# Sums of the rectified channels: from fp16 column products on TensorE to a running fp32 total on GpSimd

## The diff under test

The two products with ones leave the chunk. GpSimd adds both parts of chunks 0 to 29 to `acc`, 128 x 512 fp32, each as soon as VectorE has stored the low part of the chunk. After the last chunk TensorE multiplies a fp32 matrix of ones by `acc`, and then sums the last two chunks as before. GpSimd clears `acc` for the next image when that sum is done.

```diff
--- before.py
+++ after.py
@@ -168,6 +168,7 @@
         relu_hi = sb("relu_hi", [P, NCH])
         xsum = sb("xsum", [P, KH])
         gap = sb("gap", [P, KH])
+        acc = sb("acc", [P, CHUNK])
         hid_raw = sb("hid_raw", [P, HID // P])
         hid = sb("hid", [P, HID // P])
         zc = sb("zc", [P, 1])
@@ -232,12 +233,13 @@
         oh_in = [sem(f"oh_in{i}") for i in range(2)]
         ms_done, hist_done = sem("ms_done"), sem("hist_done")
         fcw_in = sem("fcw_in")
-        hsum = sem("hsum")
+        hsum, summed = sem("hsum"), sem("summed")
         l_pe, l_act, l_dve = sem("l_pe"), sem("l_act"), sem("l_dve")
         e_out, e_in = sem("e_out"), [sem(f"e_in{i}") for i in range(2)]
         mix_ready = sem("mix_ready")
         passed = {e: sem("passed_" + e) for e in ("sp", "pool", "act", "dve", "pe")}
-        SETUP = 16
+        SETUP = 17
+        SUMS = NCH - 2
         CX, C2, CV, CS = XSLOTS, 2, 2, 2
 
         XI = 16 * XQ // XSLOTS
@@ -467,11 +469,30 @@
         def _(pool):
             PL = nc.gpsimd
             pool.sem_inc(glo_done, C2)
+            pool.sem_inc(summed, 1)
             for i in range(2):
                 PL.memset(side[i][:, :], 0.0).then_inc(setup, 1)
                 PL.memset(ends[i][:, :], 0.0).then_inc(setup, 1)
+            PL.memset(acc[:, :], 0.0).then_inc(setup, 1)
             pool.wait_ge(setup, SETUP)
             pool.sem_inc(passed["pool"], 1)
+
+            def sum_chunk(n, j, s):
+
+                done = n * (2 * SUMS + 1) + j * 8 + 2 * s
+                pool.wait_ge(lo_done, n * NCH + j * 4 + (s + 1 + C2))
+                total = acc[:, :].rearrange("p (t b c) -> p t b c", t=4, b=NCB)
+                for h in range(2):
+                    pool.wait_ge(summed, done + (1 + h))
+                    pool.sem_inc(passed["pool"], 1)
+                    PL.tensor_tensor(total, total, hT_tiles(h, j * 2 + s // 2, s % 2), ALU.add).then_inc(summed, 1)
+
+            def phase_a(n):
+                with pool.Fori(0, J4 - 1) as j:
+                    for s in range(4):
+                        sum_chunk(n, j, s)
+                for s in range(2):
+                    sum_chunk(n, J4 - 1, s)
 
             def copy_columns(to, rows, i):
                 for x in range(PAD):
@@ -500,6 +521,9 @@
                 pool.sem_inc(passed["pool"], 1)
                 for i in range(2):
                     load_ends(i, i)
+                pool.wait_ge(hsum, n + 1)
+                pool.sem_inc(passed["pool"], 1)
+                PL.memset(acc[:, :], 0.0).then_inc(summed, 1)
                 with pool.Fori(0, NCB // 2 - 1) as jj:
                     for i in range(2):
                         pool.wait_ge(conv_ready, n * P + jj * (2 * CB) + ((i + 1) * CB + CY))
@@ -513,6 +537,7 @@
                         PL.tensor_tensor(glo[s % 2], gl[s], gh[s % 2], ALU.subtract).then_inc(glo_done, 1)
 
             with pool.Fori(0, B) as n:
+                phase_a(n)
                 phase_c(n)
                 phase_d(n)
 
@@ -1165,9 +1190,6 @@
                                   skip_group_check=True)
                 mm.then_inc(ha_ready, 1)
                 pe.wait_ge(lo_done, n * NCH + jj * 8 + (i + 1))
-                if jj * 8 + i >= 2:
-                    relu_sum(jj * 8 + i - 2)
-
                 T.matmul(ps[2 + g][:, :], ones16[0:BL + 1, :], bias_hl[:, :], start=True, stop=False, skip_group_check=True)
                 for r in range(ROWS):
                     for h in range(KH):
@@ -1179,7 +1201,7 @@
 
             def relu_sum(c):
                 for h in range(2):
-                    mm = T.matmul(ps[5][:, :], ones16[:, :], hT_tiles(h, c // 2, c % 2), start=(c == 0 and h == 0),
+                    mm = T.matmul(ps[5][:, :], ones16[:, :], hT_tiles(h, c // 2, c % 2), start=False,
                                   stop=(c == NCH - 1 and h == 1), skip_group_check=True)
                 return mm
 
@@ -1203,6 +1225,9 @@
                 pe.wait_ge(ha_out, n * NCH + (NCH + C2))
                 pe.wait_ge(lo_done, n * NCH + (NCH + C2))
                 pe.sem_inc(passed["pe"], 1)
+                pe.wait_ge(summed, n * (2 * SUMS + 1) + (2 * SUMS + 1))
+                pe.sem_inc(passed["pe"], 1)
+                T.matmul(ps[5][:, :], ones[:, :], acc[:, :], start=True, stop=False, skip_group_check=True)
                 relu_sum(NCH - 2)
                 relu_sum(NCH - 1).then_inc(hsum, 1)
```

## The program it belongs to

```python
h = jnp.einsum('bchw,oc->bohw', x, pw1_w) + pw1_b[None, :, None, None]
gap = h.mean(axis=(2, 3))
hid = jax.nn.relu(gap @ fc1_w.T + fc1_b)
scores = jax.nn.sigmoid(hid @ fc2_w.T + fc2_b)
_, idx = jax.lax.top_k(scores, k)
...
h = jax.nn.relu(h)
gap2 = h.mean(axis=(2, 3))
offsets = jnp.tanh(gap2 @ off_w.T + off_b).reshape(B, 3, 2)
# three depthwise convolutions (3, 5, 7) with weights made from offsets,
# a second projection, and x added back
...
# second layer: project to 16 maps, FFT, histogram of angles, gain, inverse FFT, add back
```

## Baseline

| | |
|---|---|
| median of 3 runs | 4759.99 us (4758.89 to 4765.35) |
| profiled execution | 4754.21 us, span 4752.4 us |
| mean granted TensorE clock | 0.94 |
| TensorE products, busy | 4119.8 us, 87% |
| VectorE, busy | 2855.4 us, 60% |
| ScalarE, busy | 2555.5 us, 54% |
| GpSimd, busy | 1471.2 us, 31% |
| chain that ended last | TensorE 52%, VectorE 15%, issue 10%, DMA 10% |

### One profiled run, no edit

How to read it: one execution, slowest core, us unless ns; L and a number is a source line. 1 busy time by engine, 2 the same in 40 slices (tenths; PEclk the granted TensorE clock), 3 DMA queues, 4 the chain that set the end, 5 groups by cost and what they waited for, 6 DMA issues and landing times.

```text
span 4752.4 us, 104321 instructions
## 1 busy us (share of the span) xinstructions
PE 4119.8 (87%) x31008; PEld 2881.2 (61%) x31008; DVE 2855.4 (60%) x5691; ACT 2555.5 (54%) x4265; POOL 1471.2 (31%) x1416
## 2 busy tenths in 40 slices
PE   7789978899788997889978999789997899978973
PEld 4676656666576655666566565665656656566650
DVE  5872479625795257842679427793368823787233
ACT  5674556545565455654656546564465644565420
POOL 1345113350143502334024440334303252122520
PEclk9899989999899998999989999899998999989985
DMA  5369649995499955998569984799747997489948
GB/s 164 115 215 333 224 115 309 321 327 184 135 314 330 321 166 159 309 332 293 168 182 315 333 294 141 210 313 329 267 143 229 315 332 249 132 256 313 335 166 296
DMA packets 869375, 1186.36 MB, mean 250 GB/s; under 512 B 122622, under 2 KB 519343, under 8 KB 869072
## 3 DMA queue, kind: packets, MB, share of 16 engines
q1 hardware_dynamic: 819920, 1144.61, 72.6%
q0 software_dynamic: 49152, 37.87, 3.8%
HBM read 666.27 MB, written 478.15 MB: 241 GB/s over the span
## 4 chain that ended last, share of the span: by engine, by line
PE 52%; DVE 15%; issue 10%; DMA 10%; SPq 7%; ACT 4%; DVEq 0%; ACTq 0%
PE ps L1316 21%; PE ps L1326 9%; DMA conv_out<-work 8%; PE ps L1175 5%; DVE work L872 4%; PE ps L1263 4%; SPq L369 3%; PE ps L1159 3%; DVE work L877 2%; DVE work L723 2%; ACT side L575 2%; PE ps L1164 2%; PE ps L1182 2%; ACT work L602 1%; PE ps L1171 1%
## 5 line engine op out<-in xcount | busy, mean ns | idle before, releaser
L1263 PE MATMUL ps<-work,arena 128*128 128x384 f16 x3072 | 1056.1, 344 | 188.9 <-DVE work L877 127.8
L929 DVE SCALAR_TENSOR_TENSOR yst<-ps,xr 128x512 f32<-128x512 f32 x512 | 329.7, 686 | 1053.6 <-PE ps L1316 1050.5
L478 POOL DMA_DIRECT2D ends<-arena x384 | 209.7, 548 | 2117.4 <-DVE arena L732 1214.9
L1263 PE MATMUL ps<-work,side 128*128 128x224 f16 x3072 | 812.8, 265 | 14.5 <-ACT side L575 13.5
L1316 PE MATMUL ps<-work,pwh 128*128 128x512 f16 x3072 | 755.2, 383 | 70.8 <-issue 70.7
L602 ACT COPY work<-ps 128x384 f32<-128x384 f32 x1024 | 469.0, 483 | 577.2 <-DMA conv_out<-work 425.9
L1263 PE MATMUL ps<-work,ends 128*128 128x192 f16 x3072 | 769.9, 251 | 0.0
L872 DVE TENSOR_TENSOR work<-work,k_mask 128x2304 f16<-128x2304 f16 x512 | 691.2, 1350 | 4.4 <-PE ps L1263 0.7
L1263 PEld LDWEIGHTS ps<-work,arena 128*128 (+1 forms) x3072 | 443.9, 144 | 330.1 <-issue 298.0
L513 POOL TENSOR_TENSOR work<-work 128x1536 f16<-128x1536 f32 x128 | 397.0, 3102 | 633.4 <-ACT work L627 633.4
L1316 PEld LDWEIGHTS ps<-work,pwh 128*128 128x128 f16 x3072 | 303.6, 104 | 384.0 <-issue 84.4
(11 more groups left out here) (197 smaller groups left out, 6422.2 us busy)
## 6 DMA issues: line engine op xcount, KB each, us to landing
xr<-in_x SPq DMA_DIRECT2D x512, 512.0 KB, 7.3
conv_out<-work SPq DMA_DIRECT2D x1024, 192.0 KB, 4.1
block_out<-yst SPq DMA_DIRECT2D x256, 512.0 KB, 5.8
xr<-block_out SPq DMA_DIRECT2D x256, 512.0 KB, 5.7
out<-yst SPq DMA_DIRECT2D x256, 512.0 KB, 4.4
arena<-conv_out SPq DMA_DIRECT2D x128, 768.0 KB, 8.1
work<-conv_out SPq DMA_DIRECT2D x120, 768.0 KB, 7.9
work<-in_onehot SPq DMA_DIRECT2D x40, 585.0 KB, 4.5
```

Source lines behind the costliest of these rows:

```text
L929: ins = V.scalar_tensor_tensor(out=yst[g][:, h, :], in0=ps[2 * g + h][:, :], scalar=1.0 / (PW1_SCALE * PW_SCALE), in1=xr[s][:, h, :], op0= ...
L1263: return T.matmul(out, lhs, rhs, start=start, stop=stop, skip_group_check=True)
```

## Forecast, written ahead of the run

It took TensorE to set the pace in the first projection, with a chunk period of 3.50 us. Its sum was 4760 + 41 + 50 + 8 = about 4855, less some overlap, 4840 us; range 4670 to 4920 us.

## Timing with the edit

Change in run time: +3.3%.

The changed kernel took 4918.95 us (median, 4917.62 to 4921.58), against 4759.44 us for the kernel before beside it: ratio 1.0334, 95% interval 1.0316 to 1.0352. It is 3.3% slower. The profiled execution has a span of 4917.0 us, 164.6 us more than before.

A forecast was written before the change was run, and what follows sets the result against it.

The forecast's parts named there:

- The main cause: VectorE's input subtraction with two SBUF operands and GpSimd's SBUF-reading adds exclude each other; slower, chance 0.65.
- the two column-sum products: First projection, 30 of 32 chunks in 8 images: removing them takes at most 103 to 127 us off TensorE's path.
- The other side that the forecast named: VectorE and GpSimd do not disturb each other, TensorE's period falls by its removed work: 4665 us; chance of faster 0.30.
- the subtraction and the adds of a chunk take turns: First projection: 3.67 us of turns per chunk make the subtraction late for the next product, +0.17 x 240 = +41 us.
- a wait of about 1.15 us in some 12 chunks: Images 1 to 7, where VectorE also does histogram and peak work: little hidden, 0.6 x 12 x 7 = +50 us.
- the fp32 product at the end: One per image at its end, estimated at twice the removed pair: 8 x 1.06 = 8 us.
- an overlap without a source: Final step of the sum: about 4855 us, less some overlap, gives 4840 us.

## Review

### Why the prediction was right in its direction and near its upper end

The forecast was slower, 4840 us in a range of 4670 to 4920; measured were 4918.95 us against 4759.44, ratio 1.0334. The main cause is the one that it named: GpSimd's adds read SBUF, and VectorE's instructions with two SBUF operands and the adds do not run at the same time. Without the adds the kernel took 4724.66 us, 0.8% faster than before, so the adds cost 194 us and not the move of the sums as such. With every add in place, but the second operand of VectorE's input subtraction (128 x 512, two per chunk) taken from PSUM, it took 4791.63 us: 127 of the 194 us go with where that one operand lies. The subtraction's mean went from 685 ns before to 1129 ns, and with the PSUM operand it was 682 ns. The measured time lies 1 us inside the range, and 79 us above the 4840: the direction and the mechanism were right, the size was half of what came, and that the range held is luck.

The mechanism. A chunk's low part is done, GpSimd may start, and VectorE starts its own subtraction at the same moment. The subtraction gets its turn first, the add waits for it; then the second subtraction waits for the whole add (1.65 us in place of 0.69), and the second add falls on the next thing that VectorE does. The Trainium skill, "SBUF — State Buffer", section "Who interferes with whom", says that a VectorE instruction with two SBUF inputs contends with a GpSimd instruction that reads SBUF and not with one that only writes it. The runs agree on both sides: 1129 ns beside adds, 687 ns beside memsets of 1378 ns. The same section says that copies, casts and tensor_scalar in a mode that uses two ports contend with GpSimd; that agrees with a TENSOR_SCALAR of 0.23 us that took 1.17 us behind a memset.

The steps one by one. The steps speak of two stretches of images 1 to 7: chunks 0 to 14 of the first projection, and chunk 15 on to the products that use the means, where VectorE also computes peaks and gain.

- The forecast let the two column-sum products hold TensorE 0.43 to 0.53 us per chunk, so that 103 to 127 us leaves the path. The size per chunk was right: 3.49 us fell to 3.06 us in the first image once the adds were out, 0.43 us. The multiplication by 240 chunks was wrong. With the adds out the whole kernel gained only 37 us: in chunks 0 to 14 it gained 4.8 us per image, but from chunk 15 on it took 68.5 us where before took 68.3, since much of what single chunks gained turned into waits for VectorE and the end of the stage grew by 1.5 us. The other side that the forecast named, 4665 us for engines that do not disturb each other, was out of reach for this reason; the kernel without adds took 4725 us.
- It let the subtraction and the adds of a chunk take turns, 3.67 us per chunk against 3.50, so +41 us. This missed. In the first image the period with the adds was 3.40 us, shorter than before. An add took 1.17 us alone, as assumed, but turns overlap: a held subtraction ends 0.55 us after the add's end and not 0.69, and the second add runs largely beside the instructions that store the low part (0.88 us for four, one operand in PSUM), which it does not hold. So where TensorE set the pace, the gain and the turns nearly cancel: -0.4 us in image 0, -4.8 us in chunks 0 to 14 of the other seven together.
- It counted, where VectorE is full, a wait of about 1.15 us in some 12 chunks, of which 0.6 stays, in 7 images: +50 us. This is the term that decided, and it was mis-sized by a factor of three: the stretch from chunk 15 on grew from 68.3 to 91.1 us in each of seven images, together +159.8 us. Both adds of a chunk are paid there, not one: VectorE's busy time in the stretch rose by 26.1 us per image for 30 adds, 0.9 us of each 1.3 us add. By the recorded lengths of its instructions, which overlap a little, it is 17.0 us in the input subtraction and 9.9 us in peak and gain instructions, some of them of 0.23 to 0.41 us alone and 1.2 to 1.4 us behind an add. Before, VectorE was busy for 51.8 of the 60.3 us between the starts of chunks 15 and 31; the 9.76 of 10 us that the forecast went by is a full part of that. After, it was busy for 77.3 of 81.2 us: only some 5 of the 26 us went into idle time.
- It counted 8 us for the fp32 product at the end. About right: the start of the last chunk to the mean products takes 0.75 us longer in the images where it is shortest (7.95 to 8.70 us), 6 us in eight. In five images of the changed kernel and three of the one without adds it is 1.7 us more; in exactly those the granted clock over these microseconds was 0.84, and 1.00 in the others. The forecast had no term for the clock; this part of it is some 8 us.
- The sum: the terms as written, 4760 + 41 + 50 + 8, give 4859 us and not 4855, and the step from there to 4840 is an overlap without a source. It came as near as it did because errors partly cancelled: the +41 us that did not come, and 110 us too little in VectorE's full stretch.

GpSimd had no work in this stage, but that did not make it free: it could read SBUF only when VectorE was not using two operands there. Left open: some 10 us of the loss lie outside the first projection, in the changed kernel and in the one without adds alike (10.0 and 10.4 us), and none with both the adds and the products in (-0.7 us). So they do not come from the adds; their cause stays open.

### What to carry to other kernels

Before work goes to an idle GpSimd, list what VectorE runs beside it and where each operand lies: here an instruction with two operands in SBUF was held until an add that reads SBUF was over (1129 ns in place of 685 in the mean), and one with an operand in PSUM was not (682 ns). Casts and TENSOR_SCALARs from SBUF to SBUF were held too. Price such a move in the stretch where VectorE is nearly full, at nearly the full length of every GpSimd instruction, and count TensorE's gain only in chunks where TensorE sets the pace. If both must run, look for operands of VectorE that can lie in PSUM: one stand-in operand there took away two thirds of the loss here (127 of 194 us).

### What was not expected of the hardware

Work of GpSimd that only writes SBUF is not free for VectorE either: memsets of 1378 ns in place of the adds cost 55 us (4779.33 against 4724.66), and VectorE's instructions grew by 54 us in six TENSOR_SCALARs and one COPY from SBUF to SBUF, such as a TENSOR_SCALAR of 128 x 130 fp32 that took 1.17 us in place of 0.23, while subtractions with two SBUF operands kept 687 ns. Not every one-source instruction waits: in the changed kernel a TENSOR_REDUCE over 180 elements of SBUF that started with 1.09 us of an add still to run kept its 0.32 us, and a TENSOR_SCALAR of a single element its 0.14. And the size of the held instruction hardly matters: a TENSOR_TENSOR of 130 elements (1.24 us in place of 0.29) lost as much as one of 512 (1.65 in place of 0.69), since what is left of the add sets the wait.
